# Scan stage of a hybrid layer: C's rows by DMA, two pairs of decay banks, and one scan over both channel halves

**Profile.** How to read it: one execution, slowest core, us unless ns; L and a number is a source line. 1 busy time by engine, 2 the same in 40 slices (tenths; PEclk the granted TensorE clock), 3 DMA queues, 4 the chain that set the end, 5 groups by cost and what they waited for, 6 DMA issues and landing times. The chain is left out here.

```text
span 1847.5 us, 25699 instructions
## 1 busy us (share of the span) xinstructions
PE 1510.1 (82%) x7892; PEld 786.0 (43%) x7917; DVE 1074.3 (58%) x1700; ACT 745.4 (40%) x1176; POOL 691.0 (37%) x480
## 2 busy tenths in 40 slices
PE   5877877888766599899878879988987869999980
PEld 2333333333332366566523333433433336665660
DVE  7898889889888343245338366466454634432342
ACT  5545645555532244345332523423432224443430
POOL 4677667758647308330160010110110060426006
PEclk8999989989968799999978889999997879999995
DMA  5331111112310212221340202211210021213112
GB/s 164 115 114 70 47 69 69 65 50 69 130 46 23 83 40 83 67 66 52 73 88 5 53 10 44 53 27 29 53 39 15 3 93 30 69 54 83 41 50 77
DMA packets 105221, 111.27 MB, mean 60 GB/s; under 512 B 17826, under 2 KB 96164, under 8 KB 100516
## 3 DMA queue, kind: packets, MB, share of 16 engines
q1 hardware_dynamic: 96932, 93.22, 17.8%
q0 software_dynamic: 8192, 16.79, 3.2%
HBM read 77.19 MB, written 32.37 MB: 59 GB/s over the span
## 5 line engine op out<-in xcount | busy, mean ns | idle before, releaser
L642 POOL TENSOR_TENSOR dbu<-u,wd_sb 128x1024 f32<-128x1024 f32 x128 | 300.3, 2351 | 116.5 <-DVE h L1764 115.6
L1902 DVE TENSOR_TENSOR hid<-sg,score 128x512 f32<-128x512 f32 x156 | 107.2, 687 | 294.6 <-PE score L1292 285.7
L1234 PE MATMUL score<-hc,ident 128*128 128x512 f32 x512 | 267.0, 647 | 4.5 <-DVE gated L1741 4.5
L1764 DVE TENSOR_TENSOR_SCAN h<-bank,dbu 128x512 f32<-128x512 f32 x176 | 209.2, 1210 | 51.6 <-ACT bank L914 29.1
L2025 DVE RECIPROCAL otn<-bank 128x512 f32<-128x512 f32 x32 | 107.4, 3358 | 190.0 <-PE bank L1538 190.0
L914 ACT ACTIVATE bank<-dt,a_neg 128x512 f32<-128x512 f32 x176 | 119.3, 686 | 161.7 <-DVE h L1764 151.3
L700 POOL DMA_INDIRECT xnT<-sorted_y,row x96 | 90.9, 946 | 228.3 <-DMA sorted_y<-y_sb 200.4
L1309 PEld LDWEIGHTS bank<-wd_sb,hidT 128*128 128x128 f32 x1248 | 152.7, 193 | 47.7 <-issue 47.5
L1309 PE MATMUL bank<-wd_sb,hidT 128*128 x1248 | 166.5, 277 | 3.3 <-ACT hidT L945 3.3
L1292 PE MATMUL bank<-wg_sb,xgT 128*128 x312 | 165.6, 613 | 2.6 <-ACT xgT L931 2.6
L1292 PE MATMUL score<-wu_sb,xgT 128*128 x312 | 163.0, 605 | 0.0
(11 more groups left out here) (231 smaller groups left out, 2264.4 us busy)
## 6 DMA issues: line engine op xcount, KB each, us to landing
wd_sb<-b_rows SPq DMA_DIRECT2D x32, 1024.0 KB, 4.7
xg<-sorted_x SPq DMA_DIRECT2D x156, 64.0 KB, 1.9
sorted_y<-y_sb SPq DMA_DIRECT2D x156, 64.0 KB, 1.6
qk_parts<-qk_p SPq DMA_DIRECT2D x8, 768.0 KB, 3.7
qs<-qk_parts SPq DMA_DIRECT2D x96, 64.0 KB
ks<-qk_parts SPq DMA_DIRECT2D x96, 64.0 KB
sorted_x<-zeros SPq DMA_DIRECT2D x2, 2496.0 KB, 11.7
wd_sb<-in_L_ffn_Wdown_dram SPq DMA_DIRECT2D x2, 2048.0 KB, 8.0
```

The costliest lines, as they stand in the source:

```text
L642: nc.gpsimd.tensor_tensor(dbu[:, n % 2, :, :], u[:, p, :, :], b_sb[:, n % (2 * QUAD), None, :].to_broadcast([P, J, L]), ALU.mult).then_inc ...
L1234: mm = nc.tensor.matmul(bank_y[j][:, :], ident[:, :], hc[:, q, j, :], start=(n == 0), stop=(n == NS - 1))
L1764: vec.tensor_tensor_scan(h[:, n % 2, j, :], decay[(J * n + j) % DECAYS][:, :], dbu[:, n % 2, j, :], 0.0, ALU.mult, ALU.add).then_inc(s_h, 1)
L1902: vec.tensor_tensor(hid[:, p, :], sg[:, p, :], bank[2 + p][:, :], ALU.mult).then_inc(s_hd, 1)
```

**Starting point.**

| what | before |
|---|---|
| median of 3 runs | 1859.98 us (1855.66 to 1863.1) |
| profiled execution | 1849.28 us, span 1847.5 us |
| busy share of the span | PE 82%, DVE 58%, ACT 40%, POOL 37% |
| busy from 200 to 300 us (in the scan stage) | PE 81.06, DVE 82.45, ACT 55.72, POOL 68.86 us |
| scan of one half (L1764) | 256 of 1210 ns |
| product with C's row (L1734) | 128 of 1196 ns |
| decay of one half (L914) | 256 of 686 ns |
| dbu (L642), dt (L620), u (L630) | 2351, 2416, 2340 ns each |
| matmul that selects C's row (L1225) | 128 of 405 ns |
| VectorE product of 512 columns from PSUM (L1902) and from SBUF (L2027) | 687 and 692 ns |
| four B rows to all partitions | 1024 KB, 4.7 us from issue to landing |
| waits of the scans, all batches | 67.4 us: 51.6 + 15.8 |
| four accumulating matmuls (L1234) at 211.59 us, and elsewhere from 201 to 270 us | 3.06 us, mostly 1.88 us |

**Task.**

```python
A = -jnp.exp(A_log)                              # 256 channels x 16 states
delta = jax.nn.softplus(x @ W_delta + b_delta)
Bm = x @ W_B                                     # 16 states
Cm = x @ W_C
def step(h, inp):
    d_t, x_t, B_t, C_t = inp
    dA = jnp.exp(d_t[..., None] * A)
    h = dA * h + (d_t * x_t)[..., None] * B_t[:, None, :]
    y_t = jnp.einsum('bdn,bn->bd', h, C_t)
    return (h, y_t)
_, ys = lax.scan(step, h0, xs)
ssm = ys.transpose(1, 0, 2) + x * D_skip
...
gated = ssm * jax.nn.silu(x_gate)
return gated @ W_out + b_out
```

**Modification.** C's rows are stored to DRAM together with B's and are loaded, four at a time, with a broadcasting DMA of their own. The bf16 parts of C, their two GpSimd subtractions, the selecting matrix and its matmuls go. The decays of both halves lie side by side in a pair of PSUM banks, in two such pairs instead of three single banks. The column where the second half begins is set to zero once, and the decay of position 0 of that half is never written, so that one scan of 1024 columns serves both halves. ScalarE's reads of units 5 to 8, the SiLU and the first half of the softplus move one step earlier; GpSimd's dt moves from step 13 to 12. TensorE's units stay where they were.

```diff
@@ GpSimd
                     if not (isinstance(b, int) and b == 0 and n < 2):
-                        pool.wait_ge(s_h, 2 * (NS * b + n - 1))
+                        pool.wait_ge(s_h, NS * b + n - 1)
...
-                    if not last and n == 10:
-                        ssm_split_bc(b + 1, 1 - p, 0)
                     if not last and n == 12:
-                        ssm_split_bc(b + 1, 1 - p, 1)
-                    if not last and n == 13:
                         ssm_dt(b + 1, 1 - p)
@@ queue of SyncE
                     sp.dma_start(b_sb[:, ts(q % 2, QUAD), :],
-                                 b_dram[p:p + 1, ts(q, QUAD), :].to_broadcast([P, QUAD, L])).then_inc(s_bld[q % 2], 16)
+                                 bc_dram[p:p + 1, ts(q, QUAD), :].to_broadcast([P, QUAD, L])).then_inc(s_bld[q % 2], 16)
+
+                    if not (isinstance(b, int) and b == 0 and q < 2):
+                        sp.wait_ge(s_hc, NS * b + QUAD * (q - 1))
+                    sp.dma_start(c_sb[:, ts(q % 2, QUAD), :],
+                                 bc_dram[p:p + 1, ds(NS + QUAD * q, QUAD), :].to_broadcast([P, QUAD, L])).then_inc(s_cld[q % 2], 16)
@@ ScalarE
-                for k in {3: (0, 1), 4: (2,), 5: (3,), 6: (4,), 8: (5,), 10: (6,), 11: (7,), 12: (8,)}.get(n, ()):
+                for k in {3: (0, 1), 4: (2,), 5: (3,), 6: (4,), 7: (5,), 9: (6,), 10: (7,), 11: (8,)}.get(n, ()):
                     ssm_read(b, p, k)
-                if n == 8:
+                if n == 7:
                     ssm_silu(b, p)
-                if n == 12:
-                    ssm_soft(b, 0)
-                    ssm_soft(b, 1)
+                if n in (11, 12):
+                    ssm_soft(b, n - 11)
...
                 for n in range(NS):
+                    if n == 0:
+                        act.wait_ge(s_dt, b + 1)
+
+                    if not (first and n < 2):
+                        act.wait_ge(s_h, NS * b + n - 1)
                     for j in range(J):
-                        i = J * n + j
-                        if i == 0:
-                            act.wait_ge(s_dt, b + 1)
-
-                        if i >= DECAYS:
-                            act.wait_ge(s_h, J * NS * b + i + 1 - DECAYS)
...
-                        nc.scalar.activation(decay[i % DECAYS][:, :], dt[:, p, j, :], ACT.Exp,
+
+                        skip = min(j, 1)
+                        nc.scalar.activation(decay[n % 2][:, L * j + skip:L * (j + 1)], dt[:, p, j, skip:], ACT.Exp,
                                              scale=a_neg[:, j, n:n + 1]).then_inc(s_da, 1)
                     if not last:
                         ssm_prepare(b + 1, 1 - p, n)
@@ TensorE
                 for n in range(NS):
-                    ssm_row_c(b, p, n)
                     if n:
                         ssm_accumulate(b, n - 1, (n - 1) % 2)
@@ VectorE
-                vec.tensor_tensor(hc[:, q, :, :], h[:, q, :, :], bank_c[:, None, :].to_broadcast([P, J, L]),
+                vec.tensor_tensor(hc[:, q, :, :], h[:, q, :, :], c_sb[:, n % (2 * QUAD), None, :].to_broadcast([P, J, L]),
                                   ALU.mult).then_inc(s_hc, 1)
...
-                    for j in range(J):
-                        dve.wait_ge(s_da, 2 * (NS * b + n) + j + 1)
...
-                        vec.tensor_tensor_scan(h[:, n % 2, j, :], decay[(J * n + j) % DECAYS][:, :], dbu[:, n % 2, j, :], 0.0,
-                                               ALU.mult, ALU.add).then_inc(s_h, 1)
+                    dve.wait_ge(s_da, J * (NS * b + n + 1))
+                    dve.wait_ge(s_dbu, NS * b + n + 1)
+
+                    if not (first and n < 2):
+                        dve.wait_ge(s_hc, NS * b + n - 1)
+                    vec.tensor_tensor_scan(h[:, n % 2, :, :].rearrange("p j l -> p (j l)"), decay[n % 2][:, :],
+                                           dbu[:, n % 2, :, :].rearrange("p j l -> p (j l)"), 0.0,
+                                           ALU.mult, ALU.add).then_inc(s_h, 1)
```

More of the change, by code:

```diff
@@ L65, in hybrid_layer_kernel @@
     QUAD = 4
-    DECAYS = 3
     NH = 16
@@ L135, in hybrid_layer_kernel @@
         w_delta_sb = tmp("w_delta_sb", [P, J, DI])
-        w_bc_sb = tmp("w_bc_sb", [P, J, 3, 2 * NS])
+        w_bc_sb = tmp("w_bc_sb", [P, J, 2 * NS])
         w_out_sb = tmp("w_out_sb", [P, J, D])
@@ L148, in hybrid_layer_kernel @@
         conv_diag = tmp("conv_diag", [P, J, KC, P])
-        pick = tmp("pick", [3 * 2 * NS, NS, P], bf16)
         gact = tmp("gact", [P, 2, 2 * J, L])
@@ L154, in hybrid_layer_kernel @@
         u = tmp("u", [P, 2, J, L])
-        bc_f = tmp("bc_f", [3 * 2 * NS, L])
-        bc_r = tmp("bc_r", [2 * 2 * NS, L])
-        bc3 = tmp("bc3", [3 * 2 * NS, 2, L], bf16)
+        bc_f = tmp("bc_f", [2 * NS, L])
+        c_sb = tmp("c_sb", [P, 2 * QUAD, L])
         dbu = tmp("dbu", [P, 2, J, L])
@@ L166, in hybrid_layer_kernel @@
         soft = tmp("soft", [P, J, L])
-        decay, bank_c = bank[0:DECAYS], bank[3]
+        decay = [score[i][:, :, :].rearrange("p a b -> p (a b)") for i in range(2)]
         b_sb = wd_sb[:, :, :, :].rearrange("p e c d -> p e (c d)")
-        bank_y = [bank[4], bank[5]]
+        bank_y = [bank[0], bank[1]]
         bank_pre = [bank[6], bank[7]]
@@ L259, in hybrid_layer_kernel @@
         sorted_y = [nc.dram_tensor(f"sorted_y{c}", (NB * P, D), fp32).ap() for c in range(2)]
-        b_dram = nc.dram_tensor("b_rows", (2, NS, L), fp32).ap()
+        bc_dram = nc.dram_tensor("bc_rows", (2, 2 * NS, L), fp32).ap()
         qk_dram = nc.dram_tensor("qk_parts", (2, 2, 3, P, L), bf16).ap()
@@ L282, in hybrid_layer_kernel @@
         s_soft = sem("s_soft")
-        s_bc = sem("s_bc")
         s_dt = sem("s_dt")
         s_u = sem("s_u")
-        s_bcs = sem("s_bcs")
-        s_bc2 = sem("s_bc2")
-        s_bc3 = sem("s_bc3")
         s_bst = sem("s_bst")
         s_bld = [sem(f"s_bld{q}") for q in range(2)]
-        s_cb = sem("s_cb")
+        s_cld = [sem(f"s_cld{q}") for q in range(2)]
+        s_edge = sem("s_edge")
         s_da = sem("s_da")
@@ L389, in _ @@
             ]
-            for r in range(3):
-                loads.append((w_bc_sb[:, :, r, 0:NS], w_b.rearrange("(j p) n -> p j n", p=P)))
-                loads.append((w_bc_sb[:, :, r, NS:2 * NS], w_c.rearrange("(j p) n -> p j n", p=P)))
+            loads.append((w_bc_sb[:, :, 0:NS], w_b.rearrange("(j p) n -> p j n", p=P)))
+            loads.append((w_bc_sb[:, :, NS:2 * NS], w_c.rearrange("(j p) n -> p j n", p=P)))
             loads += [
@@ L397, in _ @@
             ]
-            assert len(loads) == 14
+            assert len(loads) == 10
             for dst, src in loads:
@@ L420, in ssm_rows @@
                 sp.wait_ge(s_unita, 9 * b + 7)
-                sp.dma_start(b_dram[p], bc_f[0:NS, :]).then_inc(s_bst, 16)
+                sp.dma_start(bc_dram[p], bc_f[:, :]).then_inc(s_bst, 16)
                 sp.wait_ge(s_bst, 16 * b + 16)
@@ L593, in _ @@
             pool.wait_ge(s_xn, 1)
[L594 to L602, removed]
-            nc.gpsimd.tensor_copy(identb[:, :], ident[:, :]).then_inc(s_cst, 1)
[L605 to L612, removed]
+            nc.gpsimd.tensor_copy(identb[:, :], ident[:, :]).then_inc(s_cst, 1)
             def ssm_dt(b, p):
@@ L669, in _ @@
             if "ssm" in stages:
-                for k in range(2):
-                    ssm_split_bc(0, 0, k)
                 ssm_dt(0, 0)
@@ L810, in ssm_read @@
                     if not (isinstance(b, int) and b == 0):
-                        act.wait_ge(s_bcs, b)
                         act.wait_ge(s_bst, 16 * b)
-                    nc.scalar.activation(bc_f[:, :], ps[0:96, :], ACT.Copy).then_inc(s_unita, 1)
-                    act.wait_ge(s_unita, 9 * b + 7)
-                    nc.scalar.activation(bc3[:, p, :], bc_f[:, :], ACT.Copy).then_inc(s_bc, 1)
-                else:
-                    if k == 7:
-                        ssm_bc_rest(b, p)
+                    nc.scalar.activation(bc_f[:, :], ps[0:2 * NS, :], ACT.Copy).then_inc(s_unita, 1)
+                else:
                     if k == 7 and not (isinstance(b, int) and b == 0):
@@ L824, in ssm_read @@
                                          bias=b_delta_sb[:, k - 7:k - 6]).then_inc(s_unita, 1)
-            def ssm_bc_rest(b, p):
-                act.wait_ge(s_bcs, b + 1)
-                nc.scalar.activation(bc3[0:64, p, :], bc_r[:, :], ACT.Copy).then_inc(s_bc2, 1)
             def ssm_silu(b, p):
@@ L875, in ssm_start @@
                 nc.scalar.activation(gact[:, 0, J:, :], lin[:, J:, :], ACT.Silu).then_inc(s_silx, 1)
-                act.wait_ge(s_w2, 16 * 14)
+                act.wait_ge(s_w2, 16 * 10)
                 for k in range(J):
@@ L891, in ssm_prepare @@
             def ssm_prepare(b, p, n):
-                for k in {3: (0, 1), 4: (2,), 5: (3,), 6: (4,), 8: (5,), 10: (6,), 11: (7,), 12: (8,)}.get(n, ()):
```

(52 more changed lines are left out.)

**Effect.** The edit cost 5.7% of the run time.

The changed kernel takes 1965.96 us (median of 4, 1963.78 to 1969.11), the kernel before 1861.54 us in the same series: the ratio is 1.057, with a 95% interval from 1.0539 to 1.0601. It is slower by 104 us. The forecast of 1904 us (1882 to 1930) had the direction and missed the size.

A forecast was written before the change was run, and what follows sets the result against it. VectorE was taken to set the pace in the scan stage. Longer waits in seven batches, 7 x 7.5 = 52 us, less 9 us for the long scan, gave +43 us: 1904 us, range 1882 to 1930 us.

The forecast's parts named there:

- the long scan: Scan stage, VectorE: one scan instead of two saves a start, about 0.07 us a step, 9 us over 128 steps.
- slow matmuls: TensorE in the scan stage: longer pauses make the matmuls after them slow, a few us more, put beside the sum.
- The moved reads: Scan stage: ScalarE's preparation reads one step earlier delay decays, then GpSimd's dt holds up dbu; 7.5 us a batch, 52 us.
- The product from SBUF: Scan stage, VectorE: the product with C's row costs the same from SBUF as from PSUM, 692 and 687 ns.
- The removed work: Scan stage: TensorE's 0.4 us matmul a step and GpSimd's 2.3 us a batch run beside VectorE, setting little of the end.
- The strongest way to the other side: Scan stage: ScalarE's lead of nearly a step absorbs moved reads and most waits, about 1825 us; chance of faster 0.07.

**Why the direction was right and the size too small.**

The forecast was +43 us from longer waits less a gain from the long scan, with a few us added for slow matmuls. The measured change is +104 us.

**Main cause, two costs in the scan stage.** ScalarE reads TensorE's preparation units one step after they are issued instead of two, and the product with C's row has both operands in SBUF and takes turns with GpSimd. With ScalarE's reads and GpSimd's dt put back at their old steps the kernel took 1897.86 us, 68 us less than the 1965.96 us of the changed kernel. With the product's second operand read from a PSUM bank of ones, so that C is left out of the output, it took 1936.54 us, 29 us less. With both it took 1866.15 us, within 5 us of the 1861.55 us of the kernel before.

**The moved reads: right, and sized nearly right.** The prediction reckoned one batch as waits of 6.5, 2.0, 0.7, 3.0 and 2.4 us ahead of the scans of steps 8, 10, 11, 12 and 13, together 14.6 us. The trace has 6.81, 3.94, 0.83, 3.13 and 2.29 us, together 17.0 us. Over the seven batches that prepare a successor these waits are some 118 us, where the sum had 7 x 14.6 = 102 us; 13 us of these 16 are step 10, the term of this part that was sized too small. Elsewhere the waits fell by some 8 us: the kernel before has two of 2.8 us between batches and 4.1 us in its last batch, and the changed kernel none of half a microsecond there. So over the stage the waits rose by 61.4 us (67.4 to 128.8), where 52 us stood in the sum. The cause at step 10: behind a pause of 8.23 us TensorE's accumulation took 3.67 us instead of 1.98 us, in a stretch with a granted clock of 0.58. The prediction knew such slow matmuls and put them beside the sum, at a few us. It is a matter of program order: a read behind which the next decays stand must not be reached before its unit is done.

**The product from SBUF: the step that failed.** The prediction said that the product costs the same from SBUF as from PSUM, and so put this term at nothing. It took that from two VectorE products of 512 columns that took 687 ns (one operand in PSUM) and 692 ns (both in SBUF). But the second stands in the attention stage, where GpSimd is nearly idle (19.62 us busy from 1000 to 1200 us). In the scan stage of the kernel before it is busy for 375.46 of 554.10 us. The changed kernel's products rose from 1196 to 1521 ns in the mean (128 x 325 ns = 41.6 us of VectorE), and dbu rose from 2351 to 3151 ns. The products' rise comes from 27 of the 128, and each of these met a GpSimd instruction that was under way or had just begun: dt, u and GpSimd's multiplication with the gate once each in seven batches, dbu in the six others. They took up to 3.46 us. One operand moved from PSUM to SBUF in the kernel before, and nothing else, made it 46.7 us slower, at 1908.21 us, with C left out of the output. The Trainium skill states this rule in "SBUF — State Buffer", section "Who interferes with whom": a VectorE instruction with two SBUF inputs contends with a GpSimd instruction that reads SBUF, and issue order decides which of the two blocks. The traces agree for most meetings: in the changed kernel a dbu that began 0.16 us behind a product took 3.24 us instead of 2.35 us, and ended 2.20 us after the product's end, about one free dbu later. One kind of meeting went otherwise, and there the measurement decides: with the operand moved in the kernel before, seven products of up to 4.35 us stood not only beside the dbu under way but also beside the next one, which began behind them.

**The long scan: a gain of 9 us that was not there.** The prediction took about 0.07 us a step for the saved start, a figure that no run shows. From one scan to the next an undisturbed step took 3.53 to 3.54 us after and 3.55 us before, 1 to 3 us in 128 steps. The busy time of the scans does fall by 13.1 us (306.0 to 292.9), but the durations of two scans back to back overlap in the profile: two of 1210 ns show as one stretch of 2.34 us, and the second begins 1.14 us after the first.

**The removed work: rightly given nothing.** TensorE's 128 selecting matmuls and GpSimd's two subtractions a batch ran beside VectorE. With both costs undone and this work still gone, the time was no shorter than before (1866.15 against 1861.55 us). The DMA that replaced them lands in 4.6 us, and no product waited for it.

**The strongest way to the other side** was that ScalarE's new lead absorbs the moved reads. It does get its lead, and spends it idle: 5.20 us ahead of the read of step 7, until TensorE's unit was done.

**The sum.** Waits +61.4 us, products +41.6 us and some -2 us for the scans give 101 us, where the scan stage ended 97.7 us later (699.8 against 602.1 us). What is left of the measured difference lies in the stages behind it, whose code is the same. Their length went with the granted clock: 1245.4 us at 0.91 in the profiled execution of the kernel before, 1264.2 us at 0.90 in the changed kernel, 1275.2 us at 0.89 in the one with the reads put back. Whether the changed scan stage lowers that clock is not shown.

Against the forecast, the 61 us that were missing (104 less 43) are 41.6 us of products, 9 us of waits, 7 us of scan gain that did not come, and a rest of about 3 us.

**What to carry to other kernels.**

Before moving an operand from PSUM to SBUF on VectorE, look at what GpSimd does at that time: a duration taken from a stretch with GpSimd idle says nothing of a stretch with it at work. When an engine gains a lead, its reads should not move earlier unless what they read moves too; compare the end of the producer with the time at which the reader must have finished, and count what stands behind it in program order. Value a fusion by the time from start to start of its steps, not by the sum of durations.

**What the runs showed of the hardware.**

- The exclusion works both ways, and its price depends on who is held up. In the steady steps the product started 0.16 us ahead of dbu and kept its 1.20 us, while dbu took 3.25 us and had the room. Where GpSimd was already at work, the product of the changed kernel stood still for up to 2.3 us.
- The product can also stand through more than one instruction. In the kernel before with the operand moved to SBUF, one product in each of the seven batches with a preparation took 4.32 to 4.35 us. It began during one dbu, and the next dbu, which began behind it, went ahead of it as well; the product ended 1.1 us after the second:

```profile
223.65 4.64 POOL L642 TENSOR_TENSOR dbu<-u,wd_sb 128x1024 f32<-128x1024 f32 x2
```

```profile
225.04 4.35 DVE L1734 TENSOR_TENSOR hc<-h,xnT 128x1024 f32<-128x1024 f32 x1
```

  In the changed kernel a product that began during dt got in ahead of the dbu behind it (260.81 us, 2.40 us). What decides between the two is not shown.
- It also reached instructions that issue an indirect DMA on GpSimd. In the last batch five of these scatters took 1.81 us, where those at the same place in the kernel before took 1.01 us. In the lines below a product stands still beside a dbu, although the profile has it begin 0.02 us earlier, and works when dbu is done; it ends at 668.15 us, and the scatter that began meanwhile about 0.9 us after it:

```profile
664.69 3.46 DVE L1690 TENSOR_TENSOR hc<-h,c_sb 128x1024 f32<-128x1024 f32 x1
```

```profile
664.71 2.35 POOL L622 TENSOR_TENSOR dbu<-u,wd_sb 128x1024 f32<-128x1024 f32 x1
667.22 1.81 POOL L641 DMA_INDIRECT sorted_x<-xna_early,row  x1 [0.17 <-issue]
```

- The scan, with its decays in PSUM and dbu in SBUF, never took part: it lasted 2289 or 2290 ns in the mean in the changed kernel and in each run that kept it, with GpSimd at work beside it or not.
